# Layer 0's schedule: own input buffer, front half a step up, experts later, gates fused; the mixer's roots in one operation

**Trace summary.** The page is one execution under the profiler, slowest core; times in us unless marked ns, Lnnn a source line. Parts: engine busy times, 40 slices in busy tenths (PEclk is TensorE's granted clock), DMA queues, the critical chain, the costliest instruction groups (busy, mean ns, idle before and its releaser), DMA issues. The chain is left out here.

```text
span 1237.5 us, 17686 instructions
## 1 busy us (share of the span) xinstructions
PE 1009.3 (82%) x5184; PEld 790.6 (64%) x5185; DVE 815.8 (66%) x1852; ACT 545.7 (44%) x775; POOL 530.0 (43%) x497
## 2 busy tenths in 40 slices
PE   2788898979898898988457777777637999999996
PEld 2566676758676676766323444444436989999996
DVE  3557687776868687866468888889842445554554
ACT  2544445453553445453154555554214344444441
POOL 2142626263352626354137758888730222222222
PEclk9788998988898898999578888888667999999998
DMA  7100000000000000000070000000025611111110
GB/s 231 23 1 14 1 15 1 6 10 0 14 0 14 1 14 0 5 10 1 3 275 0 1 0 18 17 17 18 30 73 197 219 50 34 34 34 41 33 34 5
DMA packets 31012, 46.16 MB, mean 37 GB/s; under 512 B 4653, under 2 KB 24750, under 8 KB 30704
## 3 DMA queue, kind: packets, MB, share of 16 engines
q1 hardware_dynamic: 21360, 31.47, 8.6%
q0 software_dynamic: 3408, 8.43, 1.8%
q10 hardware_dynamic: 6192, 5.68, 1.8%
HBM read 34.38 MB, written 11.05 MB: 37 GB/s over the span
## 5 line engine op out<-in xcount | busy, mean ns | idle before, releaser
L933 PE MATMUL l_bank<-l_split 128*128 128x512 f32 (+1 forms) x624 | 151.4, 387 | 9.9 <-DVE l_split L789 7.0
L2063 PE MATMUL moe_hidden<-l_buffers,xres 128*128 128x128 f32 x1248 | 150.3, 280 | 0.6 <-ACT xres L1994 0.6
L2063 PEld LDWEIGHTS moe_hidden<-l_buffers,xres 128*128 128x128 f32 x1248 | 147.0, 197 | 1.0 <-ACT xres L1994 1.0
L2072 PE MATMUL moe_out<-l_buffers 128*128 x624 | 141.0, 379 | 0.0
L933 PEld LDWEIGHTS l_bank<-l_split 128*128 128x128 f32 x624 | 112.4, 209 | 40.4 <-issue 16.9
L2072 PEld LDWEIGHTS moe_out<-l_buffers 128*128 128x128 f32 x624 | 115.6, 190 | 14.2
L1762 PE MATMUL l_bank<-l_buffers 128*128 128x512 f32 x192 | 102.2, 683 | 13.5 <-issue 6.2
L742 DVE SCALAR_TENSOR_TENSOR l_buffers<-l_bank,l_buffers 128x511 f32<-128x511 f32 (+2 forms) x120 | 89.0, 748 | 36.0 <-ACT l_buffers L577 33.2
L2000 ACT ACTIVATE l_buffers<-l_buffers 128x1024 f32<-128x1024 f32 x39 | 41.2, 1057 | 159.4 <-DVE l_buffers L2018 159.4
L1964 POOL TENSOR_TENSOR l_buffers<-l_buffers 128x1 f32<-128x1 f32 x39 | 22.2, 569 | 187.3 <-DVE l_buffers L2034 187.3
L506 POOL TENSOR_TENSOR l_buffers<-l_buffers 128x512 f32<-128x512 f32 x32 | 64.6, 2020 | 62.6 <-DVE l_buffers L832 62.3
(11 more groups left out here) (263 smaller groups left out, 2201.5 us busy)
## 6 DMA issues: line engine op xcount, KB each, us to landing
l_buffers<-in_w SPq DMA_DIRECT2D x16, 1024.0 KB, 6.4
l_buffers<-slots ACTq DMA_DIRECT2D x39, 129.0 KB, 2.2
xres<-in_x SPq DMA_DIRECT2D x1, 3584.0 KB, 16.8
l_buffers<-in_w_in SPq DMA_DIRECT2D x1, 1160.0 KB, 8.3
l_buffers<-in_tables SPq DMA_DIRECT2D x1, 1032.0 KB, 8.4
l_buffers<-l_buffers SPq DMA_DIRECT2D x8, 128.0 KB, 2.2
l_split<-l_own_hi SPq DMA_DIRECT2D x8, 128.0 KB
l_split<-l_own_lo SPq DMA_DIRECT2D x8, 128.0 KB
```

Of the source, the lines that this page charges most:

```text
L933: ins = mm(ps, a, b, start=(i == 0), stop=(i + 1 == len(pairs)))
L2063: ins = mm(hidden_t[s.par][:, f * P:(f + 1) * P], w1_now[:, s.par, k * FF + f * P:k * FF + (f + 1) * P], x_t[:, s.par, k], start=(k == 0), ...
L2072: ins = mm(outs[s.par][:, 0:D], h_t[:, s.par, f], weights[:, bass.ds(e * EXPERT_COLS + (KD * FF + f * D), D)], start=(f == 0), stop=(f == ...
```

**Timings so far.**

| | before |
|---|---|
| median of three runs | 1252.2 us |
| the profiled execution's own time | 1239.27 us |
| its span | 1237.5 us |
| mean granted TensorE clock | 0.886 |
| TensorE busy (matmul) | 1009.3 us, 82% |
| VectorE busy | 815.8 us, 66% |
| ScalarE busy | 545.7 us, 44% |
| GpSimd busy | 530.0 us, 43% |
| from 240 to 310 us (one turn): TensorE, VectorE, ScalarE, GpSimd busy | 60.81, 50.51, 30.94, 29.87 us |
| from 310 to 380 us (the next turn) | 61.86, 53.03, 35.92, 31.11 us |
| from 700 to 850 us (mixer of layer 1) | 113.97, 135.12, 79.10, 116.60 us |

**Reference program.**

```python
# layer 0, mixer (a state-space layer)
xn = layernorm(x) * ln_w + ln_b
z, xBC, dt = split(xn @ in_proj_w.T)               # 512, 640, 8 columns
xBC = silu(causal_conv4(xBC) + conv_b)             # xs 512, B 64, C 64
dt = softplus(dt + dt_bias); A = -exp(A_log)
y = ssd(xs * dt, dt * A, B, C) + D_skip * xs       # 8 heads of 64
yg = y * silu(z); yg = yg * rsqrt(mean(yg**2) + 1e-5) * norm_w
x = layernorm(x + (x + yg @ out_proj_w.T))
# layer 0, experts: 8 of rank 16, the best two of each token
logits = x @ Wg; w = softmax(top2(logits))
x = layernorm(x + (((x @ A) * w_of_expert) @ B))
# layer 1, mixer: rmsnorm, conv4, silu, projection, rotation, decaying sums, head mix, out projection
# layer 1, experts: 8 of width 1024, the best one of each token; layernorm
```

**Change tried.**

- `xhat` gets a buffer of its own, and VectorE writes it in step 0a instead of 0b, without the wait for the experts' norm; `x1` goes from two buffers to one.
- The whole front stage moves half a step up; the scores of B and C (`cb`) and the transposes of B (`b_tok`) are made in 3b, ahead of the decays.
- dt is made from the unsplit transposed input and an own copy of its weights with plain float32 products, interleaved with the first convolution block.
- The experts' two projections (8 and 128 columns) become one of 136, in two halves; ScalarE copies them out; VectorE weights them in place. The stage's later half moves down by a step or more: best two 1b to 2a, weights 2a to 3a, outputs 3a/3b to 4a/4b, variance 4a to 4c, norm 4b to 4d.
- Mixer of layer 1: the inverse roots of all 32 tiles in one GpSimd operation ahead of the loop, instead of one for each sequence.

```diff
@@ -241,8 +241,8 @@
     w_out = cut.take(INNER // P, D)
-    w_a = cut.take(KD, ER)
-    w_g = cut.take(KD, E0)
+    w_ag = cut.take(KD, ER + E0)
+    w_dt = cut.take(KD, HEADS)
     w_b = cut.take(D)
@@ -259,7 +259,7 @@
-    u = xhat = cut.take(TILES, D)
+    u, xhat = cut.take(TILES, D), cut.take(TILES, D)
     acc = xn_t = cut.take(KD, SEQ)
@@ -297,7 +297,7 @@
     rstd1 = cut.take(TILES)
-    x1 = cut.take(2, TILES, D)
+    x1 = cut.take(TILES, D)
@@ -305,7 +305,8 @@
     g1 = cut.take(8, TILES)
-    hw = cut.take(TILES, ER)
+    hg = cut.take(TILES, ER + E0)
+    hw, logits = hg[:, :, 0:ER], hg[:, :, ER:]
     hw_t = cut.take(TILES, P)
@@ -323,7 +324,7 @@
     conv_order = [CONV_BLOCKS - 1] + list(range(XS_BLOCKS))
-    front = banks("front", bank[0:2], [f"xn{k}" for k in range(KD)] + ["dt"] + [f"conv{m}" for m in conv_order] + ["decays", "cb"])
+    front = banks("front", bank[0:2], [f"xn{k}" for k in range(KD)] + ["dt"] + [f"conv{m}" for m in conv_order] + ["cb", "decays"])
     ssd_uses = ["b_tok", "xs0", "z0"]
@@ -339,7 +340,7 @@
     ssd = banks("ssd", bank[2:5], ssd_uses)
-    exp = banks("experts", bank[5:6], ["x1_0", "x1_1", "gates", "h", "hw", "ffn0", "ffn1"])
+    exp = banks("experts", bank[5:6], ["x1_0", "hg0", "x1_1", "hg1", "hw", "ffn0", "ffn1"])
@@ -362,7 +363,7 @@
     var1_ready, rstd1_ready, x1_ready = count("var1_ready", 1), count("rstd1_ready", 1), count("x1_ready", 1)
-    top_ready, top_exp = count("top_ready", 1), count("top_exp", 1)
+    top_ready, top_exp, hw_ready = count("top_ready", 1), count("top_exp", 1), count("hw_ready", 1)
     var2_ready, rstd2_ready, x2_ready = count("var2_ready", 1), count("rstd2_ready", 1), count("x2_ready", 1, 1)
@@ -398,8 +399,8 @@
         sp.dma_start(w_in, dram["w_in"].rearrange("(k p) n -> p k n", p=P)).then_inc(ready, 16)
-        sp.dma_start(w_a, dram["w_a"].rearrange("(k p) n -> p k n", p=P)).then_inc(ready, 16)
-        sp.dma_start(w_g, dram["w_g"].rearrange("(k p) n -> p k n", p=P)).then_inc(ready, 16)
+        sp.dma_start(w_ag, dram["w_ag"].rearrange("(k p) n -> p k n", p=P)).then_inc(ready, 16)
+        sp.dma_start(w_dt, dram["w_in"].rearrange("(k p) n -> p k n", p=P)[:, :, INNER + CONV:]).then_inc(ready, 16)
         sp.dma_start(w_b, dram["w_b"]).then_inc(ready, 16)
@@ -527,7 +528,7 @@
-            return {"4a": norm}
+            return {"4c": norm}
@@ -600,14 +601,15 @@
+            def last_silu():
+                silu(4)
+                ps = front.read(act, s, "cb")
+                front.drain(nc.scalar.copy(gm.rearrange("p j l -> p (j l)"), ps[:]), "cb")
+
             def decays_out():
-                silu(4)
-
                 ps = front.read(act, s, "decays")
...
                             "decays")
-                ps = front.read(act, s, "cb")
-                front.drain(nc.scalar.copy(gm.rearrange("p j l -> p (j l)"), ps[:]), "cb")
@@ -615,8 +617,8 @@
-            return {"1a": norm_out, "1b": lambda: first_tap(0), "2a": dt_exp, "2b": lambda: silus(0, 2, 2),
-                    "3a": run_out, "3b": lambda: silus(2, 4, 4), "4a": decays_out, "4c": first_chunk}
+            return {"0b": norm_out, "1a": lambda: first_tap(0), "1b": dt_exp, "2a": lambda: silus(0, 2, 2),
+                    "2b": run_out, "3a": lambda: silus(2, 4, 4), "3b": last_silu, "4a": decays_out, "4c": first_chunk}
@@ -668,7 +670,12 @@
-            return {"0b": lambda: x1_out(0), "1a": lambda: x1_out(1), "2a": second_best, "2b": hidden_out}
+            def projected_out(n):
+                ps = exp.read(act, s, f"hg{n}")
+                exp.drain(nc.scalar.copy(hg[:, 2 * n:2 * n + 2].rearrange("p j c -> p (j c)"), ps[:, 0:2 * (ER + E0)]), f"hg{n}")
+
+            return {"0b": lambda: x1_out(0), "1a": lambda: projected_out(0), "1b": lambda: x1_out(1),
+                    "2a": lambda: projected_out(1), "2b": second_best, "3b": hidden_out}
@@ -725,9 +732,6 @@
             def normed():
-                if not (first(s, 0) or first(s, 1)):
-
-                    dve.wait_ge(x1_ready.sem, x1_ready.upto(s, -1))
                 dve.wait_ge(rstd_ready.sem, rstd_ready.upto(s))
@@ -805,8 +809,8 @@
-            return {"start": norm, "0b": normed, "1a": split, "1b": dt_in, "2a": lambda: other_taps(1), "2b": dt_out, "3a": run_rest,
-                    "3b": lambda: other_taps(4), "4a": state_weights, "4c": first_multiply}
+            return {"start": norm, "0a": normed, "0b": split, "1a": dt_in, "1b": lambda: other_taps(1), "2a": dt_out, "2b": run_rest,
+                    "3a": lambda: other_taps(4), "4a": state_weights, "4c": first_multiply}
@@ -872,15 +876,13 @@
                 dve.wait_ge(rstd1_ready.sem, rstd1_ready.upto(s))
-                normalise(lambda j: x1[:, s.par, j], lambda j: u[:, j], mv1, rstd1).then_inc(x1_ready.sem, 1)
+                normalise(lambda j: x1[:, j], lambda j: u[:, j], mv1, rstd1).then_inc(x1_ready.sem, 1)
...
                 exp_chain.begin(s)
-                ps = exp.read(dve, s, "gates")
-                exp.drain(nc.vector.tensor_copy(gate[:, 0].rearrange("p j e -> p (j e)"), ps[:, 0:TILES * E0]), "gates")
-                exp.taken(dve, s, "gates")
-                best(gate[:, 0], g1[:, 0], gate[:, 1], gate[:, 2])
-                link(nc.vector.scalar_tensor_tensor(out=gate[:, 3], in0=gate[:, 1], scalar=-3.0e38, in1=gate[:, 0],
+                exp.taken(dve, s, "hg1")
+                best(logits, g1[:, 0], gate[:, 1], gate[:, 2])
+                link(nc.vector.scalar_tensor_tensor(out=gate[:, 3], in0=gate[:, 1], scalar=-3.0e38, in1=logits,
                                                     op0=ALU.mult, op1=ALU.add))
@@ -894,15 +896,13 @@
                 link(nc.vector.tensor_tensor(gate[:, 6], gate[:, 6], gate[:, 7], ALU.add))
-                ps = exp.read(dve, s, "h")
-                exp.drain(nc.vector.tensor_tensor(
-                    hw.rearrange("p j (e r) -> p (j e) r", r=RANK), ps[:].rearrange("p (je r) -> p je r", r=RANK),
-                    spread(gate[:, 6].rearrange("p j e -> p (j e)"), 2, RANK), ALU.mult), "h")
+                by_expert = hw.rearrange("p j (e r) -> p j e r", r=RANK)
+                nc.vector.tensor_tensor(by_expert, by_expert, spread(gate[:, 6], 3, RANK), ALU.mult).then_inc(hw_ready.sem, 1)
...
                 ins = nc.vector.tensor_tensor(v[:, 2 * n:2 * n + 2], ps[:].rearrange("p (j d) -> p j d", d=D),
-                                              x1[:, s.par, 2 * n:2 * n + 2], ALU.add)
+                                              x1[:, 2 * n:2 * n + 2], ALU.add)
                 exp.drain(ins, f"ffn{n}")
@@ -914,8 +914,8 @@
-            return {"0a": normed, "1b": best_two, "2a": weighted, "3a": lambda: residual(0), "3b": lambda: residual(1),
-                    "4a": variance, "4b": norm}
+            return {"0a": normed, "2a": best_two, "3a": weighted, "4a": lambda: residual(0), "4b": lambda: residual(1),
+                    "4c": variance, "4d": norm}
@@ -972,25 +972,38 @@
+            def conv_pairs(m):
+                c = slice(INNER + m * P, INNER + (m + 1) * P)
+                return [(a, b) for k in range(KD)
+                        for a, b in ((w_hi[:, k, c], xn_hi[:, s.par, k]), (w_hi[:, k, c], xn_lo[:, s.par, k]),
+                                     (w_lo[:, k, c], xn_hi[:, s.par, k]))]
+
             def conv_in(n):
...
                 ps = front.open(pe, s, f"conv{m}")
-                c = slice(INNER + m * P, INNER + (m + 1) * P)
-                ins = split_product(ps[:], [(w_hi[:, k, c], w_lo[:, k, c]) for k in range(KD)],
-                                    [(xn_hi[:, s.par, k], xn_lo[:, s.par, k]) for k in range(KD)])
+                pairs = conv_pairs(m)
+                for i, (a, b) in enumerate(pairs):
+                    ins = mm(ps[:], a, b, start=(i == 0), stop=(i + 1 == len(pairs)))
                 front.fill(ins, f"conv{m}")
...
             def dt_in():
-                pe.wait_ge(xn_split.sem, xn_split.upto(s))
+                for k in range(KD):
+                    front.taken(pe, s, f"xn{k}")
                 ps = front.open(pe, s, "dt")
-                c = slice(INNER + CONV, PROJ)
+                conv = front.open(pe, s, f"conv{conv_order[0]}")
+                pairs = conv_pairs(conv_order[0])
                 for j in range(TILES):
-                    t = slice(j * P, (j + 1) * P)
-                    ins = split_product(ps[:, j * HEADS:(j + 1) * HEADS],
-                                        [(xn_hi[:, s.par, k, t], xn_lo[:, s.par, k, t]) for k in range(KD)],
-                                        [(w_hi[:, k, c], w_lo[:, k, c]) for k in range(KD)])
-                front.fill(ins, "dt")
-                conv_in(0)
+                    for k in range(KD):
+                        ins = mm(ps[:, j * HEADS:(j + 1) * HEADS], xn_t[:, k, j * P:(j + 1) * P], w_dt[:, k],
+                                 start=(k == 0), stop=(k == KD - 1))
+                    if j + 1 == TILES:
```

(68 more changed lines are left out.)

**Outcome.** The kernel now needs 1.5% more time.

| | before | after |
|---|---|---|
| median | 1251.72 us (four runs) | 1270.65 us (four runs, 1267.95 to 1272.62) |
| ratio, 95% interval | | 1.015 (1.0111 to 1.019) |
| the profiled execution's own time, its span | 1239.27, 1237.5 us | 1272.26, 1270.4 us |
| mean granted TensorE clock | 0.886 | 0.872 |
| TensorE, VectorE, ScalarE, GpSimd busy | 1009.3, 815.8, 545.7, 530.0 us | 1002.2, 795.3, 567.4, 532.5 us |

The kernel is slower by 1.5%, with less work on TensorE. The loss lies wholly in layer 0; what follows it is 13 us shorter. In the kernel before, layer 0 lasts to 616.6 us, not to about 590 as told above.

The account below looks back on a forecast made before the run. TensorE was taken to set layer 0's pace, busy about 61 of 70 us a sequence. Savings 3.0 and 3.5 less losses 3.0 and 1.0 gave 2.5, 20 for eight; with the mixer's 2, 1252.2 became 1230 us, range 1208 to 1249.

Parts of the forecast that it names:

- The products saved: TensorE in layer 0: fusing the gate projection and making dt from eight products instead of 24 saves 3.0 us a sequence.
- The three waits that the new order attacked: TensorE's layer 0 waits for VectorE, 4.7 us a sequence: the new order was booked to save 3.5.
- The wrap: Next sequence's normalised input, behind the experts' variance, roots and norm: TensorE waits 4.5 us instead of 1.5, 3.0 given back.
- Another 1.0 us goes to the lower clock behind that wait and to new waits: TensorE in layer 0: 1.0 us a sequence lost to lower clock after the normalised input's wait and to new waits.
- The mixer: Layer 1: one operation for all 32 roots relieves GpSimd's loop, but the first row norm waits; 2 us gained in all.
- The strongest rival that was named: Layer 0's wrap: wait beyond 7 us, clock staying low, VectorE's period 71 us, time 1260 us; no chance of its own given.

**Why the prediction was wrong.**

The prediction was 1230 us, 22 us faster than 1252, with a range of 1208 to 1249 and 8% for slower by over 1%. Measured: 1270.7 us, ratio 1.015.

The main cause is the front stage's half step up. With it alone undone, and all else of the change kept, the kernel took 1242.9 us, 27.7 less. With only the mixer's part of the change the kernel took 1237.8 us, so layer 0's part costs 32.9 us in all; the front's half step accounts for most of that.

In the changed kernel it puts dt's fifteen small operations and two blocks of taps, with the search for the best two experts behind them, into one unbroken VectorE row of 11.0 us (306.37 to 317.36) ahead of the operation that empties the bank of the third chunk's carried product. In the kernel before, that row was 4.1 us (300.44 to 304.56). TensorE has only 5.5 us of products ahead of that chunk (303.32 to 308.85 us) and 4.6 us in it before it needs the bank, and the row itself starts only at 306.37, since its first input comes by way of ScalarE from the product of 303.32. So TensorE stands for 4.7 us in every turn. Moving only the search for the best two behind that operation cut the wait to 2.1 us and the time to 1254.7 us, 16 of the 27.7. How the rest divides isn't shown: with the front's half step undone, a turn fell by 3.2 us, of which 0.9 us was less waiting and 2.3 us faster work of TensorE outside its waits.

Point by point:

- **The products saved (gate projection fused, dt in plain float32), forecast at 3.0 us a sequence: right.** They fell by 17.9 us in six sequences, 3.0 each. The kernel got slower all the same.
- **The three waits that the new order attacked (for the last gated chunk's copy, the last convolution's bank and dt), 3.5 us booked: right, a little low.** They were 31.3 us in 6.57 turns and are 5.1 in 5.98, 3.9 us a turn less.
- **The wrap, where TensorE waits for the next sequence's normalised input, a wait of 4.5 us forecast where it was 1.5: right in kind, somewhat low.** It is 5.2 us in the mean and 5.9 to 6.2 in the steady turns; 3.7 us given back, not 3.0. With the norm's statistics and scaling shortened by 1.6 us a turn, the turn fell by 1.7 in one trace.
- **"Another 1.0 us goes to the lower clock behind that wait and to new waits": this step failed.** The new waits alone are 7.0 us a turn: 28.1 us at the output product and 13.8 us at the transposes of B, in 5.98 turns; 0.6 of them stood before at the output product. The second comes from a transpose that was moved into step 3b and there opens a scan bank that VectorE empties late; it fell to 3.4 us with the front back, but wasn't tried alone. The clock took more as well. Outside its waits TensorE needed 61.3 us a turn before (70.0 less 8.7) and 62.3 after (76.9 less 14.6), though 3.0 us of products are gone: some 4 us. By the other trace of the old layer 0 code, with only the mixer changed (turn 72.4, waits 9.2), it is some 2 us. Both are estimates, and they take in whatever else changed outside the waits.
- **The mixer, 2 us booked: right in sign, much too small.** That part alone took 1237.8 us against 1249.2, 11 us. I weighed one long operation at the start against eight short ones. What counts is where the short ones stood: behind GpSimd's other work of each turn (at 744.68 us directly behind two operations of 2.35 and 3.21 us), so that after a first wait of 10.3 us the row norm came late in six more turns, 19.6 us of TensorE's waits. The single long root cost 4.5 us more in the first wait (14.8 against 10.3 us) and removed the others.

The forecast lost 4.0 us a turn to the wrap, the clock and new waits; the traces lose 3.7 at the wrap, 7.0 to new waits and 2 to 4 to the clock. Measured between the two traces a turn got 6.9 us longer, but the trace of before has a short layer 0: with the same layer 0 code and only the mixer changed it ended at 628.5 us and not 616.6, and against its turn of 72.4 us the loss is 4.5.

The strongest rival that was named, a wait at the wrap of over 7 us with VectorE setting the period, had the right engine and the right place for half of it; it said a turn of 71 us and 1260 in all. The wait at the wrap stayed at 6.2 us and under. The rival looked only at the wrap, where I had added up VectorE's row, and not at the row between the second and third chunk, where the new order sets 11 us of VectorE against 5.5 of TensorE ahead of the chunk.

What stays open: why, with the front's half step undone, the kernel still takes 5 us more than with layer 0 wholly as before (1242.9 against 1237.8), although 3.0 us of products a sequence are saved. Its 36.3 us of waits for normalised inputs at the wrap and 16.0 at the experts' outputs point to the experts' late half, but the one other placing tried made it 23 us slower. The early front was tried only together with the fused projection.

**What to carry to other kernels.**

When an order is changed in a kernel of interlocked engines, add up, for every stretch between two points where TensorE needs something of VectorE, both engines' work in the new order; 66% busy on the average hides a row of 11 us against 5.5. Ask too when such a row can start: here it hung on a product of the same stretch. A step moved by half a slot moves its work across such a point, and a product saved on TensorE gains nothing where the stretch ends in a wait for another engine. A small operation that feeds a long chain each turn is worth taking out of the loop when its inputs are all there beforehand: here it cost 4.5 us in the first turn and removed 19.6 us of waits.

**What the runs showed of the hardware.**

**The clock.** In the changed kernel TensorE was busy for 0.78 us of the 7 us from 280 to 287; granted clock and busy time around it, and around the third chunk's wait from 313.4 to 318.1 us (the granted clock is given as a share of 2.4 GHz; 0.5 would be 1.2 GHz throughout):

```profile
273.00:280.00 7.00, 5.78 (x24) 3.45 (x23) 3.84 (x15) 2.94 (x4) 3.79 (x4) 0.76 0.00 1
280.00:287.00 7.00, 0.78 (x4) 0.29 (x3) 5.55 (x15) 0.60 (x1) 4.12 (x4) 0.74 0.01 2
287.00:291.00 4.00, 4.00 (x19) 3.91 (x20) 4.00 (x8) 2.78 (x5) 2.01 (x1) 0.59 0.00 0
291.00:313.00 22.00, 22.00 (x127) 17.09 (x125) 14.93 (x33) 15.90 (x25) 12.71 (x12) 1.00 0.03 6
313.00:318.00 5.00, 0.43 (x1) 0.00 (x0) 4.55 (x16) 0.00 (x0) 0.56 (x2) 0.96 0.00 0
318.00:322.00 4.00, 3.90 (x11) 3.22 (x12) 3.47 (x6) 0.00 (x0) 2.33 (x1) 0.62 0.00 0
```

The columns are the stretch, its length, busy us of TensorE, its weight loads, VectorE, ScalarE and GpSimd, then granted clock, DMA share and GB/s. Around the wrap the mean clock is 0.76 already in the 7 us ahead of the wait, 0.74 in the wait, 0.59 in the fully busy 4 us behind it, and full in the next 22 us. At the third chunk it is 0.96 in the wait, 0.62 in the 4 us behind it. The same eight transposes take 1.97 us behind the wrap's wait and 1.09 to 1.10 elsewhere, in the kernel before even behind waits of 2.52 and 3.30 us, and the output product behind the 4.7 us wait takes 3.42 to 3.78 us where it is 1.99 at full clock. Such a wait therefore costs about 1.6 us beyond itself, an estimate: the 4 us at 0.59 do the work of 2.4 at full clock. Low clock and long waits don't always go together: the next output product, behind a wait of 0.87 us only, took 3.56 and 3.65 us in two of the turns and 1.97 in others. The Trainium skill, "TensorE: Matmul & The Clock Gate", What's actually happening, has the array at 1.2 or 2.4 GHz only, by how busy it has been; the rows, which are means over a stretch and lie between 0.5 and 1, agree.

**Two engines on one memory.** Four operations of VectorE (128 x 256, one large input) take 1.4 us where GpSimd has no large operation beside them, and 2.1 to 4.5 us beside its operations of 512 columns. From the kernel before, VectorE and then GpSimd:

```profile
267.15 1.38 DVE L710 TENSOR_SCALAR l_buffers<-l_buffers 128x256 f32<-128x256 f32 x4
...
270.77 4.50 DVE L710 TENSOR_SCALAR l_buffers<-xres,l_buffers 128x256 f32 x4
```

```profile
269.40 2.36 POOL L462 TENSOR_TENSOR l_buffers<-l_buffers 128x512 f32<-128x512 f32 x1
271.72 1.08 POOL L464 TENSOR_TENSOR l_buffers<-l_buffers 128x512 f32<-128x512 f32 x1
272.77 1.31 POOL L506 TENSOR_TENSOR l_buffers<-l_buffers 128x512 f32<-128x512 f32 x1
274.04 1.08 POOL L489 TENSOR_TENSOR l_buffers<-l_buffers 64x512 f32<-64x512 f32 x1
```

During the 1.38 us GpSimd has only its root of 4 columns. Into the 4.50 us fall the end of L462 and three more operations of 1.08 to 1.31 us. In the changed kernel the same four operations took 3.54 us (283.40) beside three GpSimd operations of 1.04 to 1.09. It goes the other way too: L462, which took 1.03 us elsewhere, took 2.36 across VectorE's 1.21 us multiplication at 269.64, and at 204.27, where the four took 2.10 us, GpSimd's L464, begun at 202.73, took 3.49 instead of 1.03. The Trainium skill, "SBUF — State Buffer", SBUF: two separate sides, says that a VectorE operation in a mode that uses two ports, or one with two SBUF inputs beside a GpSimd operation that reads SBUF, and a GpSimd operation hold a shared port pair one at a time, for the whole instruction. The trace doesn't show the mode of these operations; one operation waiting for one operation is what the rows look like. For the wrap it means that 1.4 us of normalising became 3.54 us in every steady turn of the changed kernel, where it stands beside GpSimd's products; in the kernel before it took 4.5 and 2.1 us by turns.

**A root by its columns.** GpSimd's power of 4 columns took 1.0 us and that of 32 columns 5.4 us, about 0.16 us a column beyond a start of 0.4, an estimate from the two.
